# When the cross keys, the key-part stores and the routing of a decoder layer are issued

**Profiler page.** How to read it: one execution, slowest core, us unless ns; L and a number is a source line. 1 busy time by engine, 2 the same in 40 slices (tenths; PEclk the granted TensorE clock), 3 DMA queues, 4 the chain that set the end, 5 groups by cost and what they waited for, 6 DMA issues and landing times.

```text
span 598.6 us, 11817 instructions
## 1 busy us (share of the span) xinstructions
PE 537.9 (90%) x4097; PEld 305.7 (51%) x4097; DVE 448.5 (75%) x1284; ACT 329.1 (55%) x665; POOL 166.0 (28%) x331
## 2 busy tenths in 40 slices
PE   4875999974988999999999999988999999999993
PEld 3753676653665555455554554554544544544441
DVE  2988998864788988788888888663676776776754
ACT  2542577654665878778777877874343242332220
POOL 3544556643664443222323223210000000000000
PEclk9987899998899999999999999997999999999998
DMA  8888868878523315324152457204314413414310
GB/s 187 206 180 153 222 226 189 180 169 171 168 77 64 62 43 109 84 64 97 51 119 57 89 97 126 64 9 136 125 35 131 143 48 124 145 36 142 127 36 18
DMA packets 51502, 67.44 MB, mean 113 GB/s; under 512 B 6450, under 2 KB 39386, under 8 KB 48730
## 3 DMA queue, kind: packets, MB, share of 16 engines
q1 hardware_dynamic: 50178, 66.09, 44.9%
q10 hardware_dynamic: 1264, 0.59, 0.4%
HBM read 55.39 MB, written 11.27 MB: 111 GB/s over the span
## 4 chain that ended last, share of the span: by engine, by line
PE 43%; issue 30%; DMA 11%; DVE 9%; POOL 3%; ACT 2%; SPq 1%; POOLq 0%; DVEq 0%; ACTq 0%
PE banks L853 12%; PE banks L815 11%; PE banks L832 10%; DMA qc_d<-qc_parts 9%; DMA qks_d<-kc_region 2%; DVE row_max L1368 2%; PE banks L882 1%; PE banks L864 1%; DMA kc_region<-in_ctx 1%; PE banks L1047 1%; PE banks L871 1%; ACT p_region L1149 1%; PE banks L835 1%; DVE kc_region L1326 1%; DVE ln_stats L1338 1%
## 5 line engine op out<-in xcount | busy, mean ns | idle before, releaser
L1149 ACT ACTIVATE p_region<-banks 128x512 f32<-128x512 f32 (+1 forms) x384 | 197.4, 563 | 71.8 <-PE banks L835 37.0
L1368 DVE TENSOR_REDUCE row_max<-banks 128x1 f32<-128x512 f32 x256 | 158.2, 681 | 22.5 <-PE banks L815 22.3
L815 PE MATMUL banks<-kc_region,q_region 96*128 96x512 bf16 x256 | 97.5, 382 | 6.4 <-DVE row_max L1368 5.4
L1363 DVE CUSTOM_DVE_ANT_0 banks<-banks,mask_qk 128x256 f32<-128x256 f32 (+1 forms) x256 | 83.4, 388 | 23.4 <-PE banks L815 22.9
L832 PE MATMUL banks<-q_region,kc_region 128*128 128x256 bf16 x512 | 97.1, 274 | 0.8 <-ACT p_region L1149 0.5
L1251 ACT ACTIVATE kc_region<-banks 128x512 f32<-128x512 f32 x64 | 38.2, 597 | 103.0 <-PE banks L1047 102.5
L1557 DVE TENSOR_TENSOR kc_region<-kc_region,banks 128x512 f32<-128x512 f32 x64 | 43.9, 686 | 43.3 <-PE banks L1052 29.6
L853 PE MATMUL banks<-p_region,v_cross 128*18 128x256 f32 x1024 | 68.4, 386 | 0.0
L832 PEld LDWEIGHTS banks<-q_region,kc_region 128*128 128x128 bf16 x512 | 49.1, 99 | 35.0 <-ACT p_region L1149 6.1
L1035 PE MATMUL banks<-kc_region,ks_region 128*128 128x512 f32 x128 | 65.2, 593 | 0.0
L815 PE MATMUL banks<-ks_region,q_region 96*128 96x256 bf16 (+1 forms) x256 | 44.9, 263 | 18.2 <-issue 13.9
(11 more groups left out here) (157 smaller groups left out, 819.8 us busy)
## 6 DMA issues: line engine op xcount, KB each, us to landing
kc_region<-wt_d SPq DMA_DIRECT2D x128, 128.0 KB, 2.9
kc_region<-kc_d SPq DMA_DIRECT2D x24, 384.0 KB
q_region<-qks_d SPq DMA_DIRECT2D x72, 64.0 KB
ks_region<-qks_d SPq DMA_DIRECT2D x24, 192.0 KB
q_region<-qc_d SPq DMA_DIRECT2D x72, 64.0 KB
qks_d<-kc_region SPq DMA_DIRECT2D x16, 192.0 KB, 5.6
kc_region<-in_k_plain SPq DMA_DIRECT2D x3, 896.0 KB
kc_d<-prep_region SPq DMA_DIRECT2D x6, 384.0 KB, 8.6
```

Of the source, the lines that this page charges most:

```text
L815: mm = nc.tensor.matmul(bank[:, at:at + keys], q_stack[0:KMAX, n, h, j * P:(j + 1) * P], k_stack[0:KMAX, n, h, k0:k0 + keys], start=True, ...
L1149: nc.scalar.activation(probs[k.name][:, g % 2, h % G, at:at + size], pass2_bank(x, fill)[:, 0:size], ACT.Exp).then_inc(s.p_ready, 1)
L1363: red = nc.vector.tensor_tensor_reduce(out=scores, in0=scores, in1=mask_qk[:].rearrange("p n k -> p (n k)")[:, 0:keys], scale=-1.0, scalar ...
L1368: red = nc.vector.tensor_reduce(row_max[:, j, h:h + 1], pass1_bank(x, fill)[:, at:at + keys], AX_X, ALU.max, negate=True)
```

**Old kernel.**

- profiled execution: time, span: 600.35 us, 598.6 us
- granted TensorE clock, mean: 0.968
- busy: PE, DVE, ACT, POOL: 537.9, 448.5, 329.1, 166.0 us
- DMA: moved, mean rate: 67.44 MB, 113 GB/s
- one batch's self loads: 9 x 64.0 KB queries, 3 x 192.0 KB keys
- one batch's cross loads: 9 x 64.0 KB queries, 3 x 384.0 KB keys
- constant rows of cross keys (`in_k_plain`): 3 x 896.0 KB
- stores of cross key parts (`kc_d`): 8 x 384.0 KB

**Task.**

```python
# causal self attention with alibi
attn = softmax(q @ k.T / sqrt(8) + alibi)         # 8 x 16 heads x 256 x 256
x = layernorm(x + (attn @ v) @ W_out)
# cross attention on ctx_1024, without a mask
attn = softmax(Q @ K.T / sqrt(8))                 # 8 x 16 heads x 256 x 512
x = layernorm(x + (attn @ V) @ Wo + bo)
# routed feed-forward: 32 real and 8 zero experts, the top 6 of score + bias
scores = softmax(x @ classifier.T)
w = 2.5 * scores where among the top 6, else 0
y = sum over e < 32 of w[:, e] * (silu(x @ Wg[e].T) * (x @ Wu[e].T)) @ Wd[e].T
y = y + x * w[:, 32:].sum()
x = layernorm(x + y)
```

**Patch.** The stores of the cross key parts, all eight in step 0 before, go to steps 0 (four), 1 (two) and 2 (two). The keys of cross batches 0 to 2, loaded in steps 2 to 4 before, are loaded two steps ahead of their use like all others, in steps 6 to 8. The constant rows of the three key buffers are loaded in steps 3 to 5 and not 2 to 4. The store of a split query is issued ahead of the nine query loads of its step and not behind them. In the last step the transposing of the feed-forward weights starts at turn 5 and not 6, and every part of the routing comes one or two turns earlier.

```diff
-FFN_T = 6
+FFN_T = 5
@@ during(i, fin, far, gone)
-                if i == 0:
-                    for b in range(B):
-                        store_kc(b)
-                elif far:
-                    if far.kind.masked or far.b >= NBUF:
-                        load_keys(far)
-                    load_queries(far, range(TERMS))
+                if i and far:
+                    load_keys(far)
                 if gone and gone.kind.masked:
                     store_query(gone)
-                if 2 <= i < 2 + NBUF:
-                    if i == 2:
+                if i and far:
+                    load_queries(far, range(TERMS))
+                for b in {0: (6, 7, 0, 1), 1: (2, 3), 2: (4, 5)}.get(i, ()):
+                    store_kc(b)
+                if NBUF <= i < 2 * NBUF:
+                    if i == NBUF:
                         sp.wait_ge(kc_stored, 16 * B)
                         for n in range(PART_BUFS):
                             sp.wait_ge(qk_stored[n], 16 * N_QK_STORES * len(range(n, B, PART_BUFS)))
-                    early = Batch(CROSS, i - 2)
-                    load_plain(early.n)
-                    load_keys(early)
+                    load_plain((B + i - NBUF) % NBUF)
@@ TensorE, last step
-                        if t == 6:
+                        if t == 5:
                             turn_x2(0)
-                        elif t == 7:
+                        elif t == 6:
                             pe.wait_ge(wt_read[0], 1)
                             logits(0)
-                        elif t == 13:
+                        elif t == 12:
                             turn_weights(0)
@@ ScalarE, last step
-                        if t == 6:
+                        if t == 5:
                             copy_x2(0)
-                        elif t == 8:
+                        elif t == 7:
                             exp_logits(0)
-                        elif t == 13:
+                        elif t == 12:
                             copy_weights(0)
@@ VectorE, last step
-                        if t == 7:
+                        if t == 6:
                             centre_logits(0)
+                        elif t == 8:
+                            route_scores(0)
+                            route_over(0)
                         elif t == 9:
-                            route_scores(0)
+                            route_ties(0)
                         elif t == 10:
-                            route_over(0)
-                        elif t == 11:
-                            route_ties(0)
-                        elif t == 12:
                             route_weights(0)
```

**After the run.** Change in run time: -3.2%.

| | before | after |
|---|---|---|
| median of 4 runs | 598.88 us | 581.39 us |
| range | 595.11 to 601.92 | 579.53 to 582.49 |
| span of the profiled execution | 598.6 us | 580.7 us |
| mean granted clock of TensorE | 0.968 | 0.98 |

A forecast was written before the change was run, and what follows sets the result against it. It took the self stage to be held by GpSimd waiting for query stores late in a full queue, and the cross stage to be paced by TensorE. 597.5 - 14 - 1.5 = 582 us; predicted 583, range 577 to 590.

The forecast's parts named there:

- The queue is full: Self stage: steps of batches 2 to 4 load 3.3 MB, 19 us at 174 GB/s; after, 2.2 MB, 12.5 us, fits 15.
- GpSimd's wait for the query store fills the difference: Self stage: 128 to 152 us does one 15 us batch's work in 24; GpSimd's waits for late stores, 14.3 us, all go.
- TensorE's three matching gaps of 13.9 us: Self stage: TensorE's three gaps, 13.9 us in total, were taken to match GpSimd's 14.3 us of waits for the query store.
- The query store ahead of nine loads: Self stage, steps 3 to 5: the split query's store goes before nine loads; part of the expected 14 us, not sized separately.
- the spread stores: Self stage: 3.1 MB of key parts stored in step 0 was counted on top of the full queue; no separate gain given.
- one turn, 1 to 2 us: Last step: TensorE's 3.0 us wait for routing weights shortens by about one turn, 1 to 2 us; 1.5 in the sum.
- The risk named: Steps 4 to 8: queries issued 3 us later stall pass 1 about 4 us each, 604 us; slower by over 1%: 0.04.

**Why the forecast came out, and which of its steps failed.**

The main cause: the keys of cross batches 0 to 2, 1,152 KB a step, no longer share the transfer queue with the self stage, where they made the stacks of the next batch land too late for TensorE. With that edit alone the kernel took 586.29 us, and the kernel before, run again beside it, 602.38 (ratio 0.9727); with everything else of the change kept and only those keys loaded early again it took 602.13 against 601.94 of the kernel before. The rest is the last step: 4.0 us in the profiled executions, 2.4 by the medians of the runs. The forecast was 583 us, from a gain of 14 and one of 1.5; the kernel went from 598.88 to 581.39.

- **"The queue is full": held, though the count was short.** The forecast counted 3.3 MB for a step of 15 us at a measured 174 GB/s, against 2.2 MB after. In the trace after, each of these steps takes 15 us with TensorE busy for 14.0, at 165 to 190 GB/s. That is 2.5 to 2.85 MB a step and not 2.2: the stores of the split query, 192 KB, and of the finished rows, 128 KB, were left out on both sides. Nor is 174 GB/s a ceiling: from 59 to 78 us the kernel before moved 232 GB/s.
- **"GpSimd's wait for the query store fills the difference": failed.** That wait, 14.3 us, ran beside the real one. With only the store put ahead of the query loads it fell to 0.9 us and the time did not move (ratio 1.0035, 0.9994 to 1.0076). With the early keys back in the new kernel it was zero and all of the loss was there. What held TensorE was the stacks of the next batch, at the pass 1 of turn 4: it went on at 148.43 us, and GpSimd's wait ended at 148.90. The query loads of these stacks were issued up to 126.40 us and the store at 127.87, in one queue; both were done some 21 to 22 us later, almost together, and the chain of waits named the later one.
- **"TensorE's three matching gaps of 13.9 us": failed.** One of the three, 5.4 us, lies at the start of the attention and is still there. The gaps that went are two, 8.4 us. The sum of 14 us came out, at 13.9, since the clock added 2.8 us, which the forecast did not count, and smaller gaps 2.7. So 14 was the right number from the wrong rows, by luck.
- **"The query store ahead of nine loads", and the spread stores: no part of the gain in the self stage.** The late keys alone brought the stretch from the first query split to the last to 122.0 us, with the store still behind the loads and all key-part stores in step 0. The new kernel with all of these stores back in step 0, run once, had the same 122.0 us.
- **The last step, "one turn, 1 to 2 us": the wait was mis-sized and the clock left out.** The wait for the routing weights shrank only from 3.0 to 2.1 us, by 0.95. Of the 4.0 us of the profiled executions 2.8 more are the clock. In the kernel before, TensorE had no work for 3.0 us; behind it its granted clock is 0.50, which is 1.2 GHz, for some 6 us, and groups of four matmuls take 1.06 us and not 0.60: 24.7 us busy for 221 matmuls against 21.9. In the kernel after, the clock stays at 1.00 behind 2.1 us without work. With the old routing kept and only the transposing of the weights moved one turn on, the wait was 1.5 us, the clock stayed at 1.00, and 3.5 of the 4.0 us came back. But the 2.8 us are no sure gain. With the early keys back and the new last step, TensorE waited for the same 2.1 us, the clock fell to 0.50, and the same stretch of matmuls took 23.6 us. The runs' medians, 585.66 us with the old last step against about 583.3 for the kernel after (its ratio of 0.9683 times 602.38), leave 2.4 us, and the intervals overlap. By the Trainium skill, "TensorE: Matmul & The Clock Gate", the part on the HAM clock gate, "the default state is throttled, and activity releases the throttle". The trace agrees: 0.50 behind both idle stretches of 3.0 and 6.45 us.
- **The risk named, queries issued 3 us later behind the store and stalling pass 1 for 4 us in five steps, 604 us: it did not come in the change itself.** (Five times 4 us on the sum of 582 make 602.) Query loads are issued later as said, from 93.50 us against 90.59, and TensorE waits for none. It did come where the queue was still full: with the store first and the keys still early, the nine loads took SyncE 15.24 us to issue and TensorE's gaps grew from 8.4 to 13.5 us.

Left open: whether the early keys really cost more one step later, with the store first, than in their old place. By the medians it is 19 us against 16, within the intervals. From the first query split to the last, in one profiled execution each, it is 16.3 us against 14.0. More of that was clock (6.0 us of matmul time against 2.8), and what set the landing of each stack is not in the trace.

**What to carry to other kernels.**

When an engine's waits and a transfer's lateness add up to the same number, compare the moments at which each waiter goes on: one that resumes before another's wait ends was not released by it. For every step between two loads that something needs, count the bytes in the queue against the rate that the trace shows under load; a transfer that has time should not be issued there, however idle the buffer is. And price a gap of TensorE by the matmuls behind it too. Where the clock falls with it, a microsecond of wait taken away can be worth four; compare several executions before counting on it, as the same wait did not always bring the clock down here.

**What the runs showed of the hardware.**

- A queue that made TensorE wait was not a full one by its busy share, nor at one fixed rate. In six windows of 4 us around stalls of TensorE of 2.2 to 6.5 us, the 16 DMA engines were busy for 0.74 to 0.90 of their time and moved 129 to 251 GB/s. Taking 1,152 KB a step out of it ended the stalls.
- Issuing a transfer is not cheap when the queue is behind. SyncE needed 3.0 to 3.4 us for nine query loads with the late keys, 3.0 to 5.8 us in the kernel before, and 15.2 and 11.2 us with the store first; one of these issues took 11.6 us. With the early keys back in the new kernel it was 11.9 and 9.9 us. The Trainium skill, "DMA: Bandwidth & Descriptors", section "Queues, rings and completion order", says that the transfers of SP have one ring on each of the 16 DMA engines and that each engine takes descriptors in ring order. The landings agree: the query store, 192 KB, took 14.7 to 21.0 us behind a backlog and 4.2 in the median without it.
- The clock had no sharp edge in the length of a wait. TensorE's granted clock was 0.50 behind waits of 3.0 us in all four profiled executions with the old last step, and cost 1.8 to 2.8 us of longer matmuls. Behind 2.1 us in the new last step it stayed at 1.00 twice and was 0.50 once, which took 1.7 us more. (The old last step waits 3.0 us in the kernel before, in the two with one edit to it, and in the new kernel with only that step put back.) In the self stage it was 0.50 behind a gap of 2.15 us with the early keys back in the new kernel. The row of a window has its length, the busy us of PE, PEld, DVE, ACT and POOL, the clock, the DMA share and GB/s:

```profile
133.65 0.61 PE L852 MATMUL banks<-p_region,v_self 128*18 128x128 f32 x3 [2.15 <-issue]
...
134.00:135.00 1.00, 1.00 (x9) 0.68 (x7) 0.05 (x1) 0.36 (x1) 0.56 (x1) 0.50 0.74 194
```

It stayed at 1.00 behind one of 2.35 us in the kernel before with only the store put first:

```profile
171.06 0.33 PE L816 MATMUL banks<-ks_region,q_region 96*128 96x256 bf16 x2 [2.35 <-issue]
...
171.00:174.00 3.00, 2.94 (x43) 2.35 (x44) 2.43 (x14) 1.07 (x3) 1.03 (x1) 1.00 0.59 146
```
